# Two-layer graph network kernel: node activations recomputed in the last stage, edge activations kept on chip

## The chip, the cores and the metric

The kernel runs on one core of one Trainium2 chip. The metric is the device time of one execution in microseconds (us), as the median of several runs; lower is better. A tensor tile here is 128 partitions by 512 float32 values, 256 KB.

## What is computed

The reference has N = 50000 nodes and E = 25000 edges, all feature vectors 128 wide. Shortened:

```python
h = relu(layernorm(x))                                   # layer 0
msg = relu(concat(h[src], h[dst], w) @ W1 + b1) @ W2 + b2
agg = segment_max(msg, dst)                              # 0 where a node has no edge
x = x + relu(concat(h, agg) @ U1 + c1) @ U2 + c2
h = relu(layernorm(x))                                   # layer 1, self loops added
dinv = rsqrt(deg)
agg = segment_sum((h @ W)[src] * dinv[src] * dinv[dst], dst) + bias
a = where(agg >= 0, agg, 0.01 * agg)
y = (a - mean(a)) * rsqrt(var(a) + 1e-5) * gamma + beta  # mean and variance over all nodes
x = x + y
```

The mean and variance of layer 1 need every row of `a` before the first row of `y` can be formed. So the activations `a` have to be stored, kept, or formed a second time.

## The kernel before

The edges are sorted by destination and cut into 49 groups of 512 (`EG` = 49, `G` = 512), the nodes into 98 tiles of 512 (`NG` = 98, the last one overlapping). One **step** handles one group of edges and two tiles of nodes; this triple is called a tile number i here, 0 to 48. Nodes without an edge are finished by the node path; the rows of nodes with edges are computed on the edge path and scattered over them by an indirect DMA. There are, behind a short setup, three stages, each a block of five instruction streams (POOL, SP, DVE, ACT, PE) that meet only in semaphores, with a barrier between blocks:

- **Stage 1** (lines 632 to 1041): gather x rows, layer 0, layer norm 1. It writes the new x of the nodes (`x1_d`) and of the edges' nodes (`xe_d`), and the normalised, rectified rows (`h_d`, with the edge rows scattered over it). DVE's `finish` (L713 to L733) forms from the variance the factor `rs1` and the offset `nb1` of each node row; ACT's `node_h` (L861) applies them.
- **Stage 2** (L1067 to L1258): layer 1 up to the activation. POOL gathers `h_d` rows by source, four indirect DMAs a tile (L1074). SP loads four kinds of tiles (L1084 to L1092), five DMAs. PE transposes and multiplies by `wg` (L1224, L1232, L1242, L1255), DVE scans over the edges (L1104), takes the leaky maximum (L1115) and the statistics (L1120). The activations of the first 36 tile numbers, two node tiles (`zn`) and one edge tile (`zr`) each, are stored by ACT's queue into `act_d` and `acte_d` (`store_nodes`, L1185, and `store_edges`, L1179); those of the last `KEPT` = 13 stay on chip, in tiles found by `kept_tile`.
- **Stage 3** (L1286 to L1415): scale and shift, transpose back, add x. For each of three tiles a step, SP loads the stored activation (L1320, not for the last 13) and the x rows (L1323), ACT applies the affine (L1396), PE transposes with four 128x128 products (L1412), DVE adds the x rows out of PSUM (L1373). ACT's queue stores the two node tiles (L1388). POOL's `scatter` copies the put indices (L1291), waits for DVE's sum and for the two stores, and issues four indirect DMAs of the edge tile `hn` into the output (L1301).

Within a stage the order of the work is the order in which each engine's `step` function is written: `steps` unrolls the first 4 steps, runs a hardware loop of 4 steps a turn up to tile 35, and unrolls the last 13. A step of one engine works on different tile numbers at once: `back(n, i, k, h)` is tile i - n. `wait` is a semaphore wait; `hold`, used on POOL and at times on DVE, is a wait followed by an instruction that raises a counter (L251):

```python
def hold(eng, signal, value):
    if not isinstance(value, int) or value > 0:
        eng.wait_ge(signal, value)
        eng.sem_inc(s_held, 1)
```

Buffers are rings; a number behind a name (`xg3`) is its place in the ring. The scatter of tile i - 4 must have landed before DVE may write tile i into the same `hn` (`o_put`).

## Time and profile before

| what | us |
|---|---|
| median of 3 runs (lowest to highest) | 1598.87 (1597.38 to 1599.94) |
| the profiled execution's own time | 1591.98 |
| its span, first to last instruction | 1590.4 |
| busy: PE, DVE, ACT, POOL | 1126.2, 1082.5, 942.0, 1036.2 |
| mean granted TensorE clock, share of 2.4 GHz | 0.838 |
| moved by DMA | 360.81 MB |

Names of engines in the profile: PE is TensorE's matmuls, PEld its weight loads, DVE VectorE, ACT ScalarE, POOL GpSimd, SP SyncE. An engine's name with a q (SPq, ACTq) stands for what it issues, DMAs among it. A timeline row gives start, duration, engine, line, operation, output and inputs by the program's names, a count, and in brackets the engine's idle time just before with what ended it. A window row gives for its stretch its length and then the busy time (and number of instructions) of PE, PEld, DVE, ACT and POOL, the granted clock (1.00 is 2.4 GHz, 0.50 is 1.2 GHz), the share of time in which the 16 DMA engines were busy, and GB/s. Durations of neighbouring instructions of one engine overlap, so the distance from start to start is what one costs in a row of them.

### The profile page before, as it was taken

How to read it: one execution, taken by the hardware profiler on the slowest of the kernel's cores; microseconds unless marked ns; L12 is line 12 of the kernel's file. 1: busy time of each engine (PE TensorE's matmuls, PEld its weight loads, DVE VectorE, ACT ScalarE, POOL GpSimd, SP SyncE). 2: the span in 40 equal slices, each digit the busy share in tenths (PEclk: the TensorE clock that was granted, in tenths of full speed). 3: DMA queues.
4: the chain of work that ended last, by engine and by line, in shares of the span. 5: the costliest groups of instructions: out<-in, count | busy, mean ns of one | idle time of the engine just before them, and what ended most of it. 6: DMA issues, size and time to landing. Idle time of an engine off the chain costs nothing. (4 is left out here: it accounts for less than half of the span.)

```text
span 1590.4 us, 27327 instructions
## 1 busy us (share of the span) xinstructions
PE 1126.2 (71%) x4920; PEld 710.9 (45%) x4920; DVE 1082.5 (68%) x4433; ACT 942.0 (59%) x1963; POOL 1036.2 (65%) x1044
## 2 busy tenths in 40 slices
PE   0198888888888887888888548888898565444440
PEld 0054454554554454454554335555666333333330
DVE  1679888888888878888887538888899732322320
ACT  0178877777777777777777525555565444333330
POOL 0657777776767777676774467777877166666665
PEclk9999998898898898899899869999999755555555
DMA  1345655555646656556654369999997699998761
GB/s 42 99 145 180 196 161 183 193 160 197 186 160 193 193 163 196 187 166 188 199 164 165 145 207 359 370 372 366 369 359 256 227 403 405 359 372 301 233 215 41
DMA packets 202381, 360.81 MB, mean 227 GB/s; under 512 B 36274, under 2 KB 40761, under 8 KB 202259
## 3 DMA queue, kind: packets, MB, share of 16 engines
q1 hardware_dynamic: 118119, 210.11, 38.7%
q10 hardware_dynamic: 52714, 93.02, 15.8%
q0 software_dynamic: 31456, 56.81, 12.4%
q14 instruction: 78, 0.64, 0.1%
q8 instruction: 14, 0.23, 0.1%
HBM read 210.06 MB, written 157.81 MB: 231 GB/s over the span
## 5 line engine op out<-in xcount | busy, mean ns | idle before, releaser
L297 POOL DMA_INDIRECT xg<-in_x,get_idx x392 | 403.2, 1029 | 220.3 <-issue 172.9
L1074 POOL DMA_INDIRECT xg<-h_d,get_idx x196 | 234.0, 1194 | 80.5 <-issue 70.2
L1301 POOL DMA_INDIRECT out_x<-hn,put_idx x196 | 190.8, 973 | 132.8 <-issue 98.4
L643 POOL DMA_INDIRECT h_d<-he,put_idx x196 | 194.6, 993 | 93.0 <-issue 53.9
L1373 DVE TENSOR_TENSOR hn<-bank,xg 128x512 f32<-128x512 f32 x49 | 33.9, 691 | 189.5 <-DMA out_x<-hn,put_idx 176.7
L900 ACT ACTIVATE hn<-xn,nb,rs 128x128 f32<-128x128 f32 x392 | 160.5, 485 | 0.0
L872 ACT ACTIVATE h1n<-x1n,nb,rs 128x128 f32<-128x128 f32 x392 | 155.5, 481 | 1.8 <-DVE nb L722 1.8
L1019 PE MATMUL bank<-ident,xg 128*128 128x128 f32 x196 | 50.9, 410 | 135.6 <-ACT hg L900 124.3
L1242 PE MATMUL bank<-ident,xg 128*128 128x128 f32 x392 | 81.4, 290 | 74.0 <-ACT xg L1189 74.0
L1007 PE MATMUL bank<-tn,u1a 128*128 128x512 f32 x196 | 123.0, 760 | 0.0
L1206 ACT ACTIVATE hn<-bank,biasc 128x512 f32<-128x512 f32 x98 | 67.3, 687 | 84.2 <-PE bank L1255 84.2
L972 PE MATMUL bank<-u,zn 128*128 128x128 f32 x784 | 113.5, 288 | 0.0
L1412 PE MATMUL bank<-ident,ze 128*128 128x128 f32 x196 | 52.6, 423 | 78.5 <-DVE hn L1373 66.7
L750 DVE TENSOR_TENSOR x1n<-bank,xn 128x512 f32<-128x512 f32 x98 | 67.5, 690 | 55.4 <-PE bank L972 32.1
L972 PEld LDWEIGHTS bank<-u,zn 128*128 128x128 f32 x784 | 94.8, 191 | 22.2 <-issue 22.2
L1412 PE MATMUL bank<-ident,hs 128*128 128x128 f32 x196 | 52.6, 421 | 73.1 <-ACT hs L1396 70.9
L1242 PEld LDWEIGHTS bank<-ident,xg 128*128 128x128 f32 x392 | 60.6, 195 | 83.8 <-ACT xg L1189 71.2
L1019 PEld LDWEIGHTS bank<-ident,xg 128*128 128x128 f32 x196 | 33.0, 205 | 144.9 <-issue 123.9
L1255 PE MATMUL bank<-tn,wg 128*128 128x512 f32 x196 | 93.1, 598 | 0.2 <-ACT tn L1198 0.2
L1396 ACT ACTIVATE hs<-hd,shift,scale 128x512 f32<-128x512 f32 x36 | 29.2, 812 | 101.0 <-PE bank L1412 50.9
L900 ACT ACTIVATE hg<-xg,nb,rs 128x128 f32<-128x128 f32 x196 | 80.1, 481 | 0.6 <-DVE nb L801 0.5
L785 DVE BATCH_NORM_STATS2 st<-xn 128x6 f32<-128x128 f32 x392 | 79.8, 276 | 0.0
(211 smaller groups left out, 2814.5 us busy)
## 6 DMA issues: line engine op xcount, KB each, us to landing
xn<-in_x SPq DMA_DIRECT2D x98, 256.0 KB, 3.3
x_d<-x1n SPq DMA_DIRECT2D x98, 256.0 KB
h_d<-h1n ACTq DMA_DIRECT2D x98, 256.0 KB, 2.0
h1n<-h_d SPq DMA_DIRECT2D x98, 256.0 KB, 5.7
out_x<-zn ACTq DMA_DIRECT2D x98, 256.0 KB
act_d<-zn ACTq DMA_DIRECT2D x72, 256.0 KB
keepb<-pen_d SPq DMA_DIRECT2D x49, 256.0 KB, 5.4
xe_d<-xe SPq DMA_DIRECT2D x49, 256.0 KB, 4.6
```

What stands on the lines that cost most here:

```text
L297: g.indirect_dma_start(out=xg[k][:, j * D:(j + 1) * D], out_offset=None, in_=x[:, :], in_offset=bass.IndirectOffsetOnAxis(ap=get_idx[k][:, ...
L643: g.indirect_dma_start(out=h_d[:, :], in_=he[k][:, j * D:(j + 1) * D], out_offset=bass.IndirectOffsetOnAxis(ap=put_idx[k][:, j:j + 1], axi ...
L872: last = s.activation(h1n[k4][:, row], x1n[k4][:, row], ACT.Relu, bias=nb1[k2][:, m:m + 1], scale=rs1[k2][:, J + m:J + m + 1])
L900: last = s.activation(to[:, j * D:(j + 1) * D], of[:, j * D:(j + 1) * D], ACT.Identity, bias=nb0[k % 2][:, m:m + 1], scale=rs0[k % 2][:, J ...
L972: last = mm(to[:, j * D:(j + 1) * D], of[:, j * P:(j + 1) * P], u2[:, :], start=False, stop=j == J - 1)
L1007: mm((BN, BM)[d][:, :], u1a[:, :], tn[d][:, :], start=True, stop=True).then_inc(a_npre, 1)
L1019: last = tr(BT[n][:, j * P:(j + 1) * P], tile[:, j * D:(j + 1) * D], ident[:, :])
L1074: g.indirect_dma_start(out=xg[k][:, j * D:(j + 1) * D], out_offset=None, in_=h_d[:, :], in_offset=bass.IndirectOffsetOnAxis(ap=get_idx[k][ ...
L1242: mm(to, xg[k][:, row], ident[:, :], start=True, stop=False)
L1255: mm(BN[d][:, :], wg[:, :], tn[d][:, :], start=True, stop=True).then_inc(b_nw, 1)
L1301: g.indirect_dma_start(out=out[:, :], in_=hn[k][:, j * D:(j + 1) * D], out_offset=bass.IndirectOffsetOnAxis(ap=put_idx[k][:, j:j + 1], axi ...
L1412: last = tr(bank[(3 * k + n) % 6][:, j * D:(j + 1) * D], oy[n][k % 2][:, j * P:(j + 1) * P], ident[:, :])
```

## The change

Stage 3 no longer reads node activations. It already loads the x rows of a node tile; from them it forms again the normalised rows, the product with `wg`, the bias and the leaky maximum, and goes on as before. For this, stage 1 saves the two factors of every node row (16 values a partition and tile) into `ln_t`. All 49 edge tiles stay on chip, in `acte`, for which the temporary tiles of stage 1 give their space. The stores of stage 2 and the activation loads of stage 3 are gone. The stores of the output move from ACT's queue to SP's, where they alternate with the loads of x rows, and each pair counts on one semaphore, so POOL's `scatter` has one `hold` for them instead of two. The cut diff:

```diff
-        act_d = nc.dram_tensor("act_d", (NG * P, G), F32, kind="Internal").ap()
+        ln_t = sb("ln_t", [P, EG * 4 * J])
...
                 def edge_relu(i, k, h):
+                    wait(dve, a_nb1, i + 1)
+                    v.tensor_copy(ln_t[:, cols(i, 4 * J)], rs1[k % 2][:, J:5 * J]).then_inc(a_ln, 1)
                     wait(dve, a_hq, i + 1)
...
-        spare = xn + xe + x1n
-        kept = spare + [sb(f"kept{n}", [P, G]) for n in range(3 * KEPT - len(spare))]
+        acte_loop = sb("acte", [P, LOOP_END * G])
+        acte_rest = [sb(f"acte{n}", [P, G]) for n in range(EG - LOOP_END)]
...
-                    if there(back(2, i, k, h)[0]) and not kept_tile(back(2, i, k, h)[0], 0):
-                        store_nodes(*back(2, i, k, h))
-                        store_edges(*back(2, i, k, h))
...
             @block.gpsimd
-                    for d in range(2):
-                        hold(g, o_st[2 * (k % 2) + d], 16 * fill2(k, h) + 16)
+                    hold(g, o_st[k % 2], 32 * fill2(k, h) + 32)
...
             @block.sync
                 def step(i, k, h):
-                    for n in range(3):
-                        if not kept_tile(i, n):
-                            wait(sp, o_y, 3 * (i - 4) + n + 1)
-                            a = block_rows(act_d, 2 * i + n) if n < 2 else block_rows(acte_d, i)
-                            sp.dma_start(oa[n][k][:, :], a).then_inc(o_ld[n][k], 16)
-                        wait(sp, o_sum, 3 * (i - 4) + n + 1)
-                        r = rows(x1_d, 2 * i + n, D) if n < 2 else block_rows(xe_d, i)
-                        sp.dma_start(ox[n][k][:, :], r).then_inc(o_ld[n][k], 16)
+                    for d in range(2):
+                        if there(back(4, i, k, h)[0]):
+                            store(*back(4, i, k, h), d)
+                        sp.dma_start(ox[2 * k + d], rows(x1_d, 2 * i + d, D)).then_inc(o_x[k], 16)
+                    wait(sp, o_sum, 3 * (i - 4) + 3)
+                    sp.dma_start(oxe[k][:, :], block_rows(xe_d, i)).then_inc(o_xe[k], 16)
...
             @block.vector
+                def node_rows(i, k, h):
+                    k2 = k % 2
+                    v.tensor_copy(ln[k2][:, :], ln_t[:, cols(i, 4 * J)]).then_inc(o_ln, 1)
+                    wait(dve, o_x[k], 32 * h + 32)
+                    wait(dve, o_ln, i + 1)
+                    for d in range(2):
+                        wait(dve, o_t, 2 * (i - 2) + d + 1)
+                        for j in range(J):
+                            row, m = slice(j * D, (j + 1) * D), J * d + j
+                            last = v.tensor_scalar(hr[2 * k2 + d][:, row], ox[2 * k + d][:, row], ln[k2][:, m:m + 1],
+                                                   ln[k2][:, 2 * J + m:2 * J + m + 1], ALU.mult, ALU.add)
+                        last.then_inc(o_r, 1)
+                def leaky(i, k, h):
+                    for d in range(2):
+                        wait(dve, o_u, 2 * i + d + 1)
+                        v.scalar_tensor_tensor(out=ua[d][:, :], in0=ua[d][:, :], scalar=SLOPE, in1=ua[d][:, :],
+                                               op0=ALU.mult, op1=ALU.max).then_inc(o_a, 1)
                 def step(i, k, h):
+                    if there(back(1, i, k, h)[0]):
+                        leaky(*back(1, i, k, h))
+                    if there(back(2, i, k, h)[0]):
+                        add_rows(*back(2, i, k, h))
+                    if there(back(-1, i, k, h)[0]):
+                        node_rows(*back(-1, i, k, h))
...
             @block.scalar
+                def hidden(i, k, h):
+                    for d in range(2):
+                        wait(act, o_t, 2 * i + d + 1)
+                        wait(act, o_w, 2 * (i - 1) + d + 1)
+                        s.activation(tn[d][:, :], BT[d][:, :], ACT.Relu).then_inc(o_h, 1)
+                def biased(i, k, h):
+                    for d in range(2):
+                        wait(act, o_w, 2 * i + d + 1)
+                        wait(act, o_y, 2 * (i - 1) + d + 1)
+                        s.activation(ua[d][:, :], BM[d][:, :], ACT.Identity, bias=biasc[:, :]).then_inc(o_u, 1)
+                def outputs(i, k, h):
+                    wait(act, o_tr, 3 * (i - 2) + 3)
+                    affine(oy[2][k % 2], acte(i)).then_inc(o_ye, 1)
+                    for d in range(2):
+                        wait(act, o_a, 2 * i + d + 1)
+                        affine(oy[d][k % 2], ua[d][:, :]).then_inc(o_y, 1)
                 def step(i, k, h):
+                    if there(back(1, i, k, h)[0]):
+                        biased(*back(1, i, k, h))
+                    if there(i):
+                        hidden(i, k, h)
+                    if there(back(1, i, k, h)[0]):
+                        outputs(*back(1, i, k, h))
...
             @block.tensor
                 def step(i, k, h):
+                    for n in range(3):
+                        if there(back(2, i, k, h)[0]):
+                            backward(*back(2, i, k, h), n)
+                        if there(i) and n < 2:
+                            forward(i, k, n)
+                    if there(i):
+                        for d in range(2):
+                            times_w(i, d)
```

Here `add_rows` holds the three additions of before, `affine` is the activation with scale and shift, `backward` the four transposes of before, `forward` four transposes of the rows `hr` into the PSUM bank `BT[n]`, and `times_w` one product of `wg` with `tn[d]` into `BM[d]`.

The order in which the engines run shows it at three places. In **stage 1 on DVE**, between the moments of one tile (`BN_AGGR mv`) and the rectification of the edge rows (`he`), before:

```order
L730 TENSOR_SCALAR he<-xe,mv,rse 128x128 x3
L737 TENSOR_SCALAR he<-he 128x512 [waits a_hq]
L760 BN_STATS st<-xe 128x6 [waits a_ne,a_ge]
L760 BN_STATS st<-xe 128x6 x3
L760 BN_STATS st<-x1n 128x6 x8
```

and now:

```order
L727 TENSOR_SCALAR he<-xe,mv,rse 128x128 x3
L734 COPY ln_t<-rs 128x16 [waits a_nb1]
L736 TENSOR_SCALAR he<-he 128x512 [waits a_hq]
L759 BN_STATS st<-xe 128x6 [waits a_ne,a_ge]
L759 BN_STATS st<-xe 128x6 x3
L759 BN_STATS st<-x1n 128x6 x8
```

One copy is new, and `rs` now also holds the offsets. In **stage 3 on DVE**, one unrolled step before (the second pair of semaphores is the loads'):

```order
L1373 TENSOR_TENSOR zn<-bank,h1n 128x512 [waits o_st2,o_ld0_3,o_tr]
L1373 TENSOR_TENSOR zn<-bank,he 128x512 [waits o_st3,o_ld1_3,o_tr]
L1373 TENSOR_TENSOR hn<-bank,xg 128x512 [waits o_ld2_3,o_tr]
```

and now:

```order
L1360 SCALAR_TENSOR_TENSOR ms<-ms 128x512 [waits o_u] x2
L1374 TENSOR_TENSOR zn<-bank,xg 128x512 [waits o_tr] x2
L1374 TENSOR_TENSOR hn<-bank,he 128x512 [waits o_xe1,o_tr]
L1346 COPY ln<-ln_t 128x16
L1353 TENSOR_SCALAR h1n<-xg,ln 128x128 [waits o_t,o_ln,o_x0]
L1353 TENSOR_SCALAR h1n<-xg,ln 128x128 x3
L1353 TENSOR_SCALAR h1n<-xg,ln 128x128 [waits o_t]
L1353 TENSOR_SCALAR h1n<-xg,ln 128x128 x3
```

The three additions now stand between the leaky maximum of the tile one younger (`ms`) and the copy and eight instructions that form the rows of the tile three younger (`h1n`). In **stage 3 on POOL**, in the loop, before:

```order
L250 ISA
L1295 UNCONDITIONAL_BRANCH [waits o_keep]
L250 ISA
L1301 DMA out_x<-hn,put_idx 50000x128 [waits o_st0,o_st1]
L1301 DMA out_x<-hn,put_idx 50000x128 x3
```

and now:

```order
L247 ISA
L1266 UNCONDITIONAL_BRANCH [waits o_keep]
L247 ISA
L1271 DMA out_x<-hn,put_idx 50000x128 [waits o_st0]
L1271 DMA out_x<-hn,put_idx 50000x128 x3
```

The first of a tile's four scatters waits for one semaphore of the stores in place of two. (The branch and `o_keep` belong to a case that these inputs do not enter.)

## Rows read from the trace of the kernel before

**Rows 1.** Busy time of each engine by stage: 1, 2 (two parts), 3
```profile
60.00:924.00 864.00, 702.26 (x2842) 412.49 (x2842) 692.58 (x3770) 653.55 (x1519) 585.93 (x577) 0.90 0.55 174
924.00:1175.00 251.00, 208.69 (x1134) 145.11 (x1134) 202.75 (x333) 131.68 (x223) 189.18 (x160) 0.96 1.00 356
1175.00:1247.00 72.00, 62.33 (x338) 42.53 (x336) 67.59 (x109) 42.75 (x72) 44.85 (x37) 0.99 0.68 226
1266.00:1500.00 234.00, 116.38 (x457) 84.02 (x455) 71.33 (x112) 87.58 (x115) 147.45 (x181) 0.52 0.97 352
```

**Rows 2.** The chain of work that ended last, by line (page, part 4)
```profile
POOL out_x L1301 7%; DMA out_x<-zn 1%; DMA out_x<-hn,put_idx 1%; POOL put_idx L1291 1%; DVE moments L1341 0%; POOLq L1301 0%; POOLq L251 0%; POOLq L250 0%; PE bank L1412 0%; DVE zn L1373 0%; POOLq L1295 0%; POOLq L1291 0%; ACT hs L1396 0%; POOLq L259 0%; DVEq L245 0%
```

**Rows 3.** POOL's timeline in stage 3: scatters of tiles 0, 15 and 48
```profile
1266.59 1.04 POOL L1301 DMA_INDIRECT out_x<-hn,put_idx  x1 [18.74 <-DVE zn L1373]
...
1363.08 0.98 POOL L1301 DMA_INDIRECT out_x<-hn,put_idx  x1 [1.40 <-issue]
...
1579.96 0.97 POOL L1301 DMA_INDIRECT out_x<-hn,put_idx  x1 [0.30 <-issue]
```

**Rows 4.** Two pieces of the chain between two tiles' scatters
```profile
1511.65 0.02 POOLq L251
1511.67 0.08 issue
```

**Rows 5.** POOL's timeline in stage 2: first gathers of tiles 0, 40, 43, then the last
```profile
925.22 1.04 POOL L1074 DMA_INDIRECT xg<-h_d,get_idx  x1 [8.97 <-DVE get_idx L1098]
...
1175.88 1.70 POOL L1074 DMA_INDIRECT xg<-h_d,get_idx  x1 [0.30 <-issue]
...
1193.72 1.50 POOL L1074 DMA_INDIRECT xg<-h_d,get_idx  x1 [0.30 <-issue]
...
1229.25 1.56 POOL L1074 DMA_INDIRECT xg<-h_d,get_idx  x1 [0.30 <-issue]
```

**Rows 6.** DVE's timeline in stage 2: the scans of two tiles, two apart
```profile
1185.23 1.27 DVE L1104 TENSOR_TENSOR_SCAN scan<-keepb,scan,bank 128x512 f32<-128x512 f32 x1
...
1196.12 1.27 DVE L1104 TENSOR_TENSOR_SCAN scan<-keepb,scan,bank 128x512 f32<-128x512 f32 x1
```

**Rows 7.** PE's timeline in stage 2: two products with wg, eight transposes
```profile
1101.59 1.88 PE L1255 MATMUL bank<-tn,wg 128*128 128x512 f32 x4
...
1104.17 1.04 PE L1232 MATMUL bank<-ident,h1n 128*128 128x128 f32 x8
```

**Rows 8.** PE at line 1255: count, shortest/median/longest in ns, first and last start
```profile
L1255 PE MATMUL bank<-tn,wg x196: 592/592/1061, 941.7 to 1241.4; 128*128 128x512 f32 x196
```

**Rows 9.** DVE's durations: four TENSOR_SCALARs, two leaky operations, an addition out of PSUM
```profile
501.94 1.11 DVE L730 TENSOR_SCALAR he<-xe,mv,rse 128x128 f32<-128x128 f32 x4
...
1210.14 1.27 DVE L1115 SCALAR_TENSOR_TENSOR kept<-hn 128x512 f32<-128x512 f32 x2
...
1260.01 0.69 DVE L1373 TENSOR_TENSOR zn<-bank,he 128x512 f32<-128x512 f32 x1
```

**Rows 10.** ACT's durations: two relus out of PSUM, an output's affine
```profile
1099.56 1.06 ACT L1198 ACTIVATE tn<-bank 128x512 f32<-128x512 f32 x2
...
1254.81 0.81 ACT L1396 ACTIVATE hs<-hd,shift,scale 128x512 f32<-128x512 f32 x1 [0.89 <-DVE shift L1360]
```

**Rows 11.** DVE in a step of stage 1: copy, and idle stretch
```profile
501.87 0.17 DVE L726 COPY put_idx<-put_t 128x4 int32 x1
...
510.39 0.69 DVE L742 TENSOR_TENSOR xe<-bank,xg 128x512 f32<-128x512 f32 x1 [1.06 <-PE bank L972]
```

**Rows 12.** The coefficient's last instruction, ahead of stage 3's first tile
```profile
1254.62 0.16 DVE L1360 TENSOR_TENSOR shift<-betac,prod 128x1 f32<-128x1 f32 x1
```

**Rows 13.** DMA issues (page, part 6): stage 1's node stores
```profile
h_d<-h1n ACTq DMA_DIRECT2D x98, 256.0 KB, 2.0
```

**Rows 14.** Stage 1: a DVE TENSOR_SCALAR group beside a scatter of POOL
```profile
508.19 1.14 DVE L805 TENSOR_SCALAR xg<-xg,mv,rs 128x128 f32<-128x128 f32 x4
...
508.30 0.98 POOL L643 DMA_INDIRECT h_d<-he,put_idx  x1 [0.30 <-issue]
```

More of the change, by code:

```diff
@@ L65, in gnn_kernel @@
     assert EQ == EFULL + 1 and EREST > 1
-    KEPT = 13
+    LOOP_END = EG - 13
     NOWHERE = 2 * N
@@ L1274, in gnn_kernel @@
         NALL = N + NE
-        oa = [hd, ms + scan, keepb]
-        ox = [h1n, he, [tile[:, 0:G] for tile in xg]]
-        def loaded(i, h):
-            return 32 * h + 32 if not kept_tile(i, 0) else 16 * ((EG - KEPT) // 4 + h + 1)
-        oy = [hs, hg, ze]
+        BT, BM, BY = bank[0:2], bank[2:4], bank[4:8]
+        ox = [xg[n // 2][:, (n % 2) * G:(n % 2 + 1) * G] for n in range(8)]
+        oxe = he
+        hr = h1n
+        ua = ms
+        oy = [scan, keepb[0:2], ze]
         oo = zn
+        ln = [sb(f"ln{n}", [P, 4 * J]) for n in range(2)]
         with nc.Block() as block:
@@ L1376, in _ @@
+                node_rows(0, 0, 0)
+                steps(dve, EG, step, 4, EG - LOOP_END)
+                for i in range(EG, EG + 2):
+                    step(i, i % 4, i // 4)
             @block.scalar
@@ L1380, in _ @@
                 act.wait_ge(o_coef, 1)
-                def store(i, k, h):
-                    for n in range(2):
-                        k4 = 2 * (k % 2) + n
-                        wait(act, o_sum, 3 * i + n + 1)
-                        if isinstance(i, int) and 2 * i + n == NG - 1:
-                            act.wait_ge(o_st[k4 - 1], 16 * (fill2(k, h) + 1))
-                        act.dma_start(rows(out, 2 * i + n, D), oo[k4][:, :]).then_inc(o_st[k4], 16)
+                def hidden(i, k, h):
[3 more added lines that the diff above has]
+                        s.activation(tn[d][:, :], BT[d][:, :], ACT.Relu).then_inc(o_h, 1)
@@ new lines, in biased, with affine @@
+                def biased(i, k, h):
[3 more added lines that the diff above has]
+                        s.activation(ua[d][:, :], BM[d][:, :], ACT.Identity, bias=biasc[:, :]).then_inc(o_u, 1)
+                def affine(to, of):
+                    return s.activation(to[:, :], of, ACT.Identity, bias=small["shift"][:, :],
+                                        scale=small["scale"][:, :])
@@ L1390, in step @@
                 def step(i, k, h):
                     for n in range(3):
-                        y = oy[n][k % 2]
-                        if not kept_tile(i, n):
-                            wait(act, o_ld[n][k], loaded(i, h))
-                        wait(act, o_tr, 3 * (i - 2) + n + 1)
-                        s.activation(y[:, :], (kept_tile(i, n) or oa[n][k])[:, :], ACT.Identity, bias=small["shift"][:, :],
-                                     scale=small["scale"][:, :]).then_inc(o_y, 1)
@@ L1418 @@
+                        if there(i) and n < 2:
+                            forward(i, k, n)
+                    if there(i):
+                        for d in range(2):
+                            times_w(i, d)
+                steps(pe, EG, step, 4, EG - LOOP_END)
+                for i in range(EG, EG + 2):
+                    step(i, i % 4, i // 4)
 _INPUTS = ["x", "src", "dst", "edge_weight", "L0_gnn_W1", "L0_gnn_b1", "L0_gnn_W2", "L0_gnn_b2", "L0_gnn_U1",
```

162 lines of the change are left out of this document (78 added, 84 removed).

## The prediction

> **What bounds the kernel now.** I read the busy time by stage first, since the three stages have different limits [rows 1]. In stage 1 (60 to 924 us) no engine is full: PE 702.3, DVE 692.6, ACT 653.6 of 864 us, DMA busy 0.55. In stage 2, while it stores (924 to 1175), the DMA engines are busy all the time (1.00); behind 1175, where the stores have ended, 0.68, and PE is at full clock. In stage 3 (1266 to 1500) DMA is again at 0.97, but PE (half clock, 0.52), DVE and ACT are half idle, and POOL is busy only 147 of 234 us. Which of them sets the end is in the chain of waits: its line is POOL's scatter, with the sequencer's pieces around it; the waits for DMA are 1% each [rows 2]. So a full DMA system is not what ends stage 3. POOL's scatters give its pace: tile 0 starts at 1266.59, tile 15 at 1363.08, so 96.49 / 15 = 6.43 us a tile, and the last scatter is issued at 1579.96 [rows 3]. In stage 2 the gathers give the pace: tile 0 at 925.22, tile 40 at 1175.88, thus 250.66 / 40 = 6.27 us a tile; the last 36 issues, from there to 1229.25, are 35 distances in 53.37 us, 6.10 us a tile, though nothing is stored any more. The issue at 1175.88 takes 1.70 us where the first took 1.04: POOL is held up in the issue itself [rows 5]. DVE, when it need not wait, takes (1196.12 - 1185.23) / 2 = 5.45 us [rows 6].
>
> **Stage 1.** Added: one copy of 128x16 a step on DVE. The nearest row is a copy of 128x4 with 0.17 us; 49 of them make 8.3 us. DVE idles 1.06 us waiting for PE in the step shown [rows 11], but not in every step. I take a quarter, **+2** (bounds 0 and +8.3). If the cover were gone, the whole 8.3 would count. The wait on `a_nb1` stands ten DVE instructions behind what it waits for: nothing.
>
> **Stage 2.** Removed: 36 x 3 stores of 256 KB, three of nine such loads' worth a tile (five loads, four gathers of 64 KB, three stores). On ACT's queue that also removes three issues a step; ACT is busy 131.7 of 251 us [rows 1], so they are worth nothing. What the bytes are worth is bounded by rows: nothing, if POOL's issue stays at its 6.27; (6.27 - 5.45) x 40 = 33 us, if DVE becomes the bound. Between them lies the part that ran without stores: 6.10 by its gathers [rows 5], which would be 7 us. Its first three tiles, 1175.88 to 1193.72, took 5.95 us each, though, and the rest, 23 distances in 35.53 us, 6.18 [rows 5]. I take 5.95 for the 40 tiles, since they follow on a loop whose rings were full, as they will be: (6.27 - 5.95) x 40 = **-13**. The leaky maximum into `acte` has the shape of the one before: nothing. Next in line behind POOL is DVE.
>
> **Stage 3, start.** Before, the coefficients are there at 1254.8 [rows 12] and POOL starts at 1266.6 [rows 3]: 11.8 us. Now, from the coefficients: copy, its wait and eight TENSOR_SCALARs of 128x128 on DVE, 2.2 + 0.4 = 2.6 (4 take 1.11 [rows 9]); the last four transposes of tile 0, 0.5 at full clock [rows 7], 0.9 with the clock at half as it is now, to 3.5; two products, each 0.94 at full clock [rows 7], 1.7 at half (1061 against 592 ns [rows 8]), to 6.9; in parallel to ACT's bias the transposes of tile 1 and their second relu, to 9.4; three affines, 2.3 spaced, to 11.7; the biases of tile 1 and its leaky maximum, which DVE has ahead of the additions, 2.1, to 13.8; three additions of some 0.6 to 0.7 [rows 9], to 15.7. The second store goes out just before and lands 2.0 us later at the least, the median of such stores in a DMA system that is half full [rows 13], so with the issues themselves the first scatter is at about 18.3, **+6.5**. Bounds: +3 at full clock; +11 if a store takes 7 us, about what was left of the 11.8 us before, once three affines, a transposition and an addition are taken off (4.4).
>
> **Stage 3, pace.** POOL keeps its four issues, copy and waits, less one `hold`. A wait and its counter cost 0.02 + 0.08 us in the chain [rows 4], where POOL does nothing else; 49 x 0.09 = **-4.4** (bounds 0 and -6). So POOL needs 6.34 a tile. The other engines' work a tile, at the rows' durations:
> - DVE: eight TENSOR_SCALARs 2.2, leaky maxima 1.3, additions 1.9 to 2.1 [rows 9], the copy and its own wait 0.4 [rows 11]: 5.9. Before: 2.1.
> - ACT: two relus 1.06, three affines 2.4, two biases at no more than an affine's 0.81 [rows 10]: 5.1.
> - PE: 8 + 12 transposes at 1.04 / 8 = 0.13, 2.6, two products 1.88 [rows 7]: 4.5 at full clock. Before: 12 transposes.
> - DMA: six tile loads' worth where nine were: 1.5 MB in 6.34 us, 248 GB/s, below the 356 that it moves in stage 2 [rows 1].
> - SP: five issues, each after the sum of four tiles before; the store stands ahead of the load into the same `xg`, both after the same sum, so nothing is queued behind a wait that it does not need. A load has about one step until `node_rows` wants it.
>
> All are under 6.34, so the removed loads give nothing here, and the added work costs nothing beyond the start. The cover is thinnest on DVE: 0.4 us a tile. If it is gone, each 0.1 us costs 4.9 us.
>
> **The clock.** Stage 3 ran at 0.52 [rows 1]. At half clock PE would need 1061 / 592 x 4.5 = 8.1 us a tile [rows 7, 8]: more than POOL's 6.34. But a PE with 8.1 us of work in 6.34 has no pause, and in stage 2, at 62.3 busy of 72 us, the clock is 0.99 [rows 1]. I count on full clock with dips.
>
> **Sum.** +2 - 13 + 6.5 - 4.4 = -9 us on the profiled execution's 1591.98 us (span 1590.4), thus 1583. The median shown is 6.9 us above that execution, so **1590 us**.
>
> **Rivals.**
> - *DVE chain (slower).* In stage 3 the tile now goes DVE, PE, ACT, PE, ACT, DVE, ACT, PE, DVE. If those waits open gaps on DVE as in stage 1, where it is busy 80% of a time in which no engine is full [rows 1], its 5.9 become 7.3 us, and stage 3 is 49 x 0.96 = 47 us longer, +38 in all: 1637. It decides from 6.34 + 9 / 49 = 6.52 us a tile on. Half of that gap gives 1613. For it: 0.4 us of slack. Against it: each stream works on other tiles at once, and stage 2 kept DVE at 67.6 of 72 us with as many hand-overs. Chance 0.19.
> - *Cold PE (slower).* The clock stays at half, 8.1 us a tile: 49 x 1.76 = 86, +77: 1676. Against it: above. Chance 0.05.
> - *Stage 2 gains all.* POOL's hold-ups vanish with the stores, DVE bounds at 5.45: -33 in place of -13: 1570. For it: DMA falls from 1.00 to below 0.7. Against it: even without stores the gathers took 5.95 to 6.18 [rows 5]. Chance 0.13.
> - *The stores were hidden.* POOL stays at 6.27: 1603. For it: 6.10 without any store. Chance 0.11.
> - *The lock.* POOL's issues would each wait for a TENSOR_SCALAR of DVE, which now has eight a tile beside POOL's four issues. If each issue waits for one, 0.28 us, a tile takes 6.34 + 1.1 = 7.4 and stage 3 is 54 us longer: 1644. Against it: a scatter in stage 1 that lies wholly beside four TENSOR_SCALARs of DVE takes 0.98 us, 0.30 after the one ahead [rows 14], no more than those of stage 3, beside an idle DVE [rows 3]. Chance 0.03. The Trainium skill, "SBUF — State Buffer", section "Who interferes with whom", says that a VectorE tensor_scalar in a two-port mode locks the port pair shared with GpSimd for its whole length, and that descriptors written by GpSimd then wait; by that rule the change would lose here. The row does not agree: the issue beside those instructions is no longer than its usual 0.97 to 1.04.
>
> The forecast has 0.49.
>
> **Range and chances.** About 0.2%, 3.2 us, is what can be told from no change. Of the forecast's case (1578 to 1602 by the bounds of its terms) 0.41 of 0.49 lies below 1595.7, and with the full gain of stage 2 that is 0.54; a small chain effect on top of a good stage 2 adds 0.02: faster 0.56. Within 0.2%: 0.05 of the forecast, 0.05 of hidden stores, 0.03 of the chain: 0.13. Slower: the rest, 0.31. The range reaches down to 1563 (full gain and +3 at the start) and up to 1618 (half of the chain's gap), and leaves out about 0.2.
>
> **What would show it.** In the profile after: stage 2 shorter by 13 us with its gathers at 5.95 us a tile and DMA under 0.8; the first scatter 18 us after the `shift` instruction; scatters of one tile to the next 6.34 us apart, with POOL's idle time ended by its own issue; PE's clock near 1.0 there; DVE near 90% busy. It is wrong if POOL's idle time ahead of a tile's first scatter is ended by DVE's addition (the chain), if PE stays at 0.5, if POOL's issues grow beyond 1.0 us in stage 3, or if the gathers stay at 6.27.

## The result, and the profile after

The changed kernel takes 1629.08 us (median of 4 runs, 1623.78 to 1635.99) against 1598.12 us (4 runs, 1592.15 to 1599.94): ratio 1.0206, 95% interval 1.0176 to 1.0236. It is 31 us slower; the forecast was 1590 us, 8 us faster, and the measured time is outside the forecast's range. The profiled execution took 1629.49 us, its span is 1627.9 us, and it moved 304.22 MB by DMA where 360.81 were moved before.

Busy time by engine (page, part 1):

```profile
PE 1233.1 (76%) x5508; PEld 770.8 (47%) x5508; DVE 1254.6 (77%) x5021; ACT 1050.0 (64%) x2159; POOL 1086.0 (67%) x1044
```

POOL has as many instructions as before (1044) and is busy 50 us longer. Busy time in windows, as [rows 1]: stage 2 in two parts, then stage 3, and last stage 3 from its first scatter to its last:

```profile
926.00:1175.00 249.00, 214.25 (x1124) 153.84 (x1125) 199.82 (x330) 131.21 (x221) 199.04 (x157) 0.90 0.78 248
1175.00:1254.00 79.00, 64.75 (x347) 43.72 (x345) 69.83 (x113) 43.60 (x74) 50.91 (x39) 1.00 0.63 197
1266.00:1500.00 234.00, 174.56 (x853) 116.38 (x852) 188.17 (x493) 158.50 (x249) 148.85 (x155) 0.89 0.67 212
1280.00:1617.00 337.00, 227.64 (x1108) 152.04 (x1106) 249.26 (x641) 206.82 (x323) 227.03 (x243) 0.86 0.64 205
```

The DMA share fell as foretold, from 1.00 to 0.78 in stage 2 and from 0.97 to 0.67 in stage 3, and the granted clock rose in stage 3 from 0.52 to 0.89. No engine is full: DVE, the busiest, has 249.26 of 337 us in stage 3. Yet both stages are longer. POOL's timeline gives the four corners, which stand against [rows 3, 5]: first and last gather, first and last scatter, and the coefficients' last instruction on DVE, against [rows 12]:

```profile
927.32 1.04 POOL L1073 DMA_INDIRECT xg<-h_d,get_idx  x1 [8.97 <-DVE get_idx L1097]
...
1235.67 1.85 POOL L1073 DMA_INDIRECT xg<-h_d,get_idx  x1 [0.30 <-issue]
...
1280.27 1.04 POOL L1271 DMA_INDIRECT out_x<-hn,put_idx  x1 [25.44 <-DMA out_x<-zn]
...
1617.48 0.97 POOL L1271 DMA_INDIRECT out_x<-hn,put_idx  x1 [0.30 <-issue]
```

```profile
1261.59 0.16 DVE L1341 TENSOR_TENSOR shift<-betac,prod 128x1 f32<-128x1 f32 x1
```

| piece, us | before | after | difference | forecast |
|---|---|---|---|---|
| start to first gather | 925.2 | 927.3 | +2.1 | +2 |
| first to last gather | 304.0 | 308.4 | +4.4 | -13 |
| last gather to first scatter | 37.3 | 44.6 | +7.3 | +6.5 |
| first to last scatter | 313.4 | 337.2 | +23.8 | -4.4 |

Together that is +37.6, the difference of the two spans (1627.9 - 1590.4 = 37.5). The medians are 31 apart: the profiled execution of the kernel before, at 1591.98 us, was 6 us faster than its median. The two steps that rest on POOL's pace are wrong by 17 and by 28 us, and both show the same thing in the groups of POOL by line. First the two groups before, then the same two after:

```profile
L1074 POOL DMA_INDIRECT xg<-h_d,get_idx x196 | 234.0, 1194 | 80.5 <-issue 70.2
L1301 POOL DMA_INDIRECT out_x<-hn,put_idx x196 | 190.8, 973 | 132.8 <-issue 98.4
...
L1073 POOL DMA_INDIRECT xg<-h_d,get_idx x196 | 250.0, 1275 | 69.2 <-issue 59.9 <-DVE get_idx L1097 9.3
L1271 POOL DMA_INDIRECT out_x<-hn,put_idx x196 | 216.8, 1106 | 135.4 <-issue 92.5 <-DMA out_x<-zn 28.1 <-DVE zn L1374 12.3
```

It is the issues themselves that take longer (250.0 us for 234.0, 216.8 for 190.8), not the waits between them (69.2 for 80.5, 135.4 for 132.8). One by one, they are not all a little longer. Most take 0.97 to 1.00 us, some take 1.2 to 3 us. POOL's timeline in stage 3 (columns as before: start, duration):

```profile
1361.59 0.98 POOL L1271 DMA_INDIRECT out_x<-hn,put_idx  x1 [1.38 <-issue]
1362.87 0.99 POOL L1271 DMA_INDIRECT out_x<-hn,put_idx  x1 [0.30 <-issue]
1364.16 2.19 POOL L1271 DMA_INDIRECT out_x<-hn,put_idx  x1 [0.30 <-issue]
1366.66 0.97 POOL L1271 DMA_INDIRECT out_x<-hn,put_idx  x1 [0.30 <-issue]
```

and DVE's beside it:

```profile
1361.35 0.69 DVE L1374 TENSOR_TENSOR hn<-bank,he 128x512 f32<-128x512 f32 x1 [0.99 <-PE bank L1448]
...
1362.16 2.14 DVE L1353 TENSOR_SCALAR h1n<-xg,ln 128x128 f32<-128x128 f32 x8
1364.22 1.29 DVE L1360 SCALAR_TENSOR_TENSOR ms<-ms 128x512 f32<-128x512 f32 x2
1365.42 1.28 DVE L1374 TENSOR_TENSOR zn<-bank,xg 128x512 f32<-128x512 f32 x2
```

The issue at 1362.87 lies wholly beside eight TENSOR_SCALARs and takes 0.99. The one at 1364.16 lies beside the two leaky maxima of line 1360, ends at 1366.35, 0.84 us after the end of the second of them (1365.51), and takes 2.19. So it is with all of them. The table counts issues over 1.15 us (durations rounded to 0.01 us), what they take above 1.0 us each, and how many of them end 0.80 to 0.90 us after the end of a DVE instruction of the line named:

| kernel, stage | long issues of 196 | above 1.0 us each, us | ends follow |
|---|---|---|---|
| before, 2 | 61 | 37.5 | 40 the product `ze` (L1112), 21 the leaky maximum (L1115) |
| before, 3 | 0 | 0 | |
| after, 2 | 58 | 54.0 | 36 the leaky maximum (L1114), 22 `ze` (L1111) |
| after, 3 | 31 | 23.9 | 31 the leaky maximum (L1360) |

These lines have one thing in common: both tensor inputs lie in SBUF (the leaky maximum reads the same tile twice). The additions (L1374) are as long, 0.69 us, read one input from PSUM, and hold nothing up. It was to be seen before the change too. POOL's timeline in stage 2 of the kernel before:

```profile
1104.39 0.99 POOL L1074 DMA_INDIRECT xg<-h_d,get_idx  x1 [0.30 <-issue]
1105.69 1.93 POOL L1074 DMA_INDIRECT xg<-h_d,get_idx  x1 [0.31 <-issue]
```

and DVE's:

```profile
1104.88 1.27 DVE L1115 SCALAR_TENSOR_TENSOR zn<-hn 128x512 f32<-128x512 f32 x2
1106.06 0.69 DVE L1112 TENSOR_TENSOR ze<-scan,hd 128x512 f32<-128x512 f32 x1
```

`ze` ends at 1106.75, the issue at 1107.62, 0.87 later. This gave the theory: **an indirect-DMA issue of POOL that meets a DVE instruction with two SBUF inputs is held until some 0.85 us after it.** By this theory the leaky maximum that the change adds to stage 3 brings the holds to a stage in which POOL has no slack, and in stage 2 the holds, not the bytes, kept the gathers at their pace. The rivals: the issues are long because DMA, PE and ACT are busier; or the chain of hand-overs paces stage 3 and the long issues are a symptom.

### The profile page after: what moved, and what is told of

Read it like the earlier page. It is cut to its first block and busy times, and to the rows that moved or that the text cites. A ratio compares the mean times of both kernels' runs of the same rounds, so it can differ in the third digit from the quotient of the medians.

```text
span 1627.9 us, 29135 instructions
## 1 busy us (share of the span) xinstructions
PE 1233.1 (76%) x5508; PEld 770.8 (47%) x5508; DVE 1254.6 (77%) x5021; ACT 1050.0 (64%) x2159; POOL 1086.0 (67%) x1044
## 2 busy tenths in 40 slices
DMA packets 171281, 304.22 MB, mean 187 GB/s; under 512 B 32818, under 2 KB 37305, under 8 KB 171155
## 5 line engine op out<-in xcount | busy, mean ns | idle before, releaser
L294 POOL DMA_INDIRECT xg<-in_x,get_idx x392 | 409.4, 1044 | 216.3 <-issue 169.9
L1271 POOL DMA_INDIRECT out_x<-hn,put_idx x196 | 216.8, 1106 | 135.4 <-issue 92.5
L1073 POOL DMA_INDIRECT xg<-h_d,get_idx x196 | 250.0, 1275 | 69.2 <-issue 59.9
L871 ACT ACTIVATE h1n<-x1n,rs 128x128 f32<-128x128 f32 x392 | 155.5, 481 | 1.8 <-DVE rs L719 1.8
L1433 PE MATMUL bank<-ident,h1n 128*128 128x128 f32 x392 | 73.0, 317 | 92.6 <-DVE h1n L1353 92.2
L1006 PE MATMUL bank<-tn,u1a 128*128 128x512 f32 x196 | 130.1, 801 | 0.0
L1398 ACT ACTIVATE tn<-bank 128x512 f32<-128x512 f32 x98 | 58.4, 598 | 101.4 <-PE bank L1433 101.3
L749 DVE TENSOR_TENSOR x1n<-bank,xn 128x512 f32<-128x512 f32 x98 | 67.2, 691 | 56.5 <-PE bank L971 31.6
L1353 DVE TENSOR_SCALAR h1n<-xg,ln 128x128 f32<-128x128 f32 x392 | 106.7, 367 | 3.2 <-DMA xg<-x_d 0.4
L1439 PE MATMUL bank<-tn,wg 128*128 128x512 f32 x196 | 104.8, 662 | 0.4 <-ACT tn L1398 0.4
L1433 PEld LDWEIGHTS bank<-ident,h1n 128*128 128x128 f32 x392 | 50.2, 160 | 108.6 <-DVE h1n L1353 96.2
L1225 PE MATMUL bank<-tn,wg 128*128 128x512 f32 x196 | 98.3, 626 | 0.3 <-ACT tn L1175 0.3
L1374 DVE TENSOR_TENSOR hn<-bank,he 128x512 f32<-128x512 f32 x49 | 33.8, 690 | 62.7 <-DMA out_x<-hn,put_idx 31.6
```

Source lines behind the costliest of these rows:

```text
L294: g.indirect_dma_start(out=xg[k][:, j * D:(j + 1) * D], out_offset=None, in_=x[:, :], in_offset=bass.IndirectOffsetOnAxis(ap=get_idx[k][:, ...
L871: last = s.activation(h1n[k4][:, row], x1n[k4][:, row], ACT.Relu, bias=rs1[k2][:, 3 * J + m:3 * J + m + 1], scale=rs1[k2][:, J + m:J + m + 1])
L1006: mm((BN, BM)[d][:, :], u1a[:, :], tn[d][:, :], start=True, stop=True).then_inc(a_npre, 1)
L1073: g.indirect_dma_start(out=xg[k][:, j * D:(j + 1) * D], out_offset=None, in_=h_d[:, :], in_offset=bass.IndirectOffsetOnAxis(ap=get_idx[k][ ...
L1271: g.indirect_dma_start(out=out[:, :], in_=hn[k][:, j * D:(j + 1) * D], out_offset=bass.IndirectOffsetOnAxis(ap=put_idx[k][:, j:j + 1], axi ...
L1353: last = v.tensor_scalar(hr[2 * k2 + d][:, row], ox[2 * k + d][:, row], ln[k2][:, m:m + 1], ln[k2][:, 2 * J + m:2 * J + m + 1], ALU.mult, ...
```

## The experiments

All of these kernels keep the number of gathers and scatters and their data. The diffs are cut to the lines that matter, and the results stand in one table at the end of the section. A "long" issue is one over 1.15 us.

### The leaky maximum of stage 3 with one input from PSUM

ACT still copies the product `BM` out of PSUM, but scaled by 0.01 (`sbias` is the bias times 0.01). DVE takes the larger of that copy and of `BM` plus bias, read from PSUM. The result is the same function; only where one operand is read differs. PE's next product into `BM` now has to wait for DVE instead of ACT.

```diff
-  v.scalar_tensor_tensor(out=ua[d][:, :], in0=ua[d][:, :], scalar=SLOPE, in1=ua[d][:, :],
-                         op0=ALU.mult, op1=ALU.max).then_inc(o_a, 1)
+  v.scalar_tensor_tensor(out=ua[d][:, :], in0=BM[d][:, :], scalar=biasc[:, :], in1=ua[d][:, :],
+                         op0=ALU.add, op1=ALU.max).then_inc(o_a, 1)
...
-  s.activation(ua[d][:, :], BM[d][:, :], ACT.Identity, bias=biasc[:, :]).then_inc(o_u, 1)
+  s.activation(ua[d][:, :], BM[d][:, :], ACT.Identity, bias=sbias[:, :], scale=SLOPE).then_inc(o_u, 1)
...
-  wait(pe, o_u, 2 * (i - 1) + d + 1)
+  wait(pe, o_a, 2 * (i - 1) + d + 1)
```

> The changed kernel, with one thing other: in stage 3 the leaky maximum reads one operand from PSUM (the product BM, plus the bias) and one from SBUF (ACT's scaled copy), in place of the same SBUF tile twice. The number and the shapes of the instructions on every engine stay. Theory (an issue of POOL that overlaps a DVE instruction with two SBUF inputs is held until about 0.85 us after that instruction's end): the 31 long scatter issues of stage 3 vanish, L1271's mean falls from 1.11 to about 0.98 us, the kernel takes 15 to 25 us less than the changed one, about 1606. Rival 1 (the scatters are long because more engines and the DMA system are busy at once): mean stays near 1.10, time within 5 us of 1629. Rival 2 (the hand-overs DVE, PE, ACT set the pace of stage 3, not POOL's issues): the mean falls but the time stays at 1629, or grows, since the product's second transposition now waits for DVE. Stage 2 stays as it is in all cases (58 of 196 gathers long).

Measured: 1600.01 us, 29 less than the changed kernel, where 15 to 25 were expected. The groups of POOL by line in this kernel:

```profile
L1075 POOL DMA_INDIRECT xg<-h_d,get_idx x196 | 247.4, 1262 | 69.9 <-issue 61.0 <-DVE get_idx L1099 9.0
...
L1273 POOL DMA_INDIRECT out_x<-hn,put_idx x196 | 191.7, 978 | 135.6 <-issue 72.4 <-DMA out_x<-zn 31.0 <-DVE zn L1376 29.5
```

Scatters: mean 978 ns, none over 1.15 us; from first to last 310.4 us, 26.8 less than in the changed kernel, and POOL's scatters are busy 25.1 us less. Stage 2, untouched, stays as it was (55 long, 307.3 us). An issue beside the new form, POOL and then DVE:

```profile
1366.53 0.98 POOL L1273 DMA_INDIRECT out_x<-hn,put_idx  x1 [0.30 <-issue]
```

```profile
1367.06 1.40 DVE L1362 SCALAR_TENSOR_TENSOR ms<-bank,biasc,ms 128x512 f32<-128x512 f32 x2
```

The pair is a little slower (1.40 us for 1.29) and starts inside the issue, which takes 0.98 all the same. DMA is busier (0.77 in 1300 to 1500 us where it was 0.69), so load is not what stretches the issues; and the hand-overs, one of them made longer, run at 6.39 us a tile (306.5 us from the first scatter of tile 0 to that of tile 48; 333.4 in the changed kernel). Both rivals fall for stage 3.

### The leaky maxima of stage 2 in the same form

The same edit for the edge and node tiles of stage 2, with ACT's copy and PE's wait altered as before; stage 3 as changed.

```diff
-  def leaky(to, of):
-      return v.scalar_tensor_tensor(out=to, in0=of[:, :], scalar=SLOPE, in1=of[:, :],
-                                    op0=ALU.mult, op1=ALU.max)
+  def leaky(to, of, raw):
+      return v.scalar_tensor_tensor(out=to, in0=raw[:, :], scalar=biasc[:, :], in1=of[:, :],
+                                    op0=ALU.add, op1=ALU.max)
```

> The changed kernel, with the leaky maxima of stage 2 (edges and nodes) reading one operand from PSUM and one from SBUF; the product ze still has two SBUF inputs, and stage 3 is as changed. Theory: a good part of the 58 long gather issues of stage 2 (54 us above 1.0 us each) goes, those that overlap ze stay; L1073's mean falls from 1.28 to 1.05 to 1.15 us and stage 2 (308 us from first to last gather) gets shorter by 10 to 25 us, to DVE's own pace of 5.5 to 5.9 us a tile. Rival (gathers are long because DMA queues are full or bytes move): mean stays at 1.28, stage 2 stays at 308.

Measured: 1598.12 us, 31 less than the changed kernel. The gathers' mean is 1.07 us; 38 long ones are left, all behind `ze`, 14.7 us in sum; first to last gather takes 272.7 us. That is more than expected (35.7 us, not 10 to 25). With the window of stage 2 (columns as in [rows 1]) it is plain what bounds it now:

```profile
960.00:1160.00 200.00, 198.10 (x1078) 134.03 (x1077) 199.56 (x322) 126.93 (x215) 154.03 (x143) 1.00 0.87 281
```

DVE is busy 199.56 of 200 us. From the first gather of tile 0 to that of tile 48 it is 268.4 us, 5.59 us a tile, near the 5.45 taken from [rows 6] for a DVE that need not wait.

### Both, and the scan's even tiles in PSUM

Both edits, and the scan of even tiles writes PSUM bank 7, so that `ze` of an even tile reads one input there; that of an odd tile still has two in SBUF.

```diff
+  scan_b = [bank[7], scan[1]]
...
-  v.tensor_tensor(ze[k % 2][:, :], scan[k % 2][:, :], hd[k][:, :], ALU.mult).then_inc(b_wd, 1)
+  v.tensor_tensor(ze[k % 2][:, :], scan_b[k % 2][:, :], hd[k][:, :], ALU.mult).then_inc(b_wd, 1)
```

> Both edits on the changed kernel, and the scan of even tiles written to a PSUM bank, so that ze of even tiles has one SBUF input. Theory: gather mean near 1.05 to 1.1 us, scatter mean near 0.98; stage 2 at 270 to 290 us, stage 3 some 20 us shorter: 1565 to 1595 us, below both kernels. Rival 1 (DVE's or PE's chain bounds stage 2 at about 6.2 anyway): not below 1600. Rival 2 (load, not instruction form): 1625 to 1640.

Measured: 1566.39 us (4 runs, 1564.94 to 1570.03), ratio to the kernel before 0.9812 (0.9793 to 0.9831): **the version that beats both**. POOL's groups by line:

```profile
L1076 POOL DMA_INDIRECT xg<-h_d,get_idx x196 | 196.9, 1004 | 85.6 <-issue 70.4 <-DVE get_idx L1100 15.2
L1274 POOL DMA_INDIRECT out_x<-hn,put_idx x196 | 191.3, 976 | 135.0 <-issue 68.0 <-DVE zn L1377 35.3 <-DMA out_x<-zn 30.3
```

Gathers take 272.5 us, scatters 310.0. Stage 2 gained nothing over the previous kernel (272.7), though 34 more issues became short: with DVE full, POOL's holds are hidden.

### The kernel before, with stage 2 freed and its stores kept

The same stage 2, in the kernel before the change: all stores and loads remain.

> The kernel before, all stores and reloads kept, with stage 2 as in the run with all leaky maxima in PSUM form (leaky maxima and the even tiles' scan). It asks what bounded stage 2 before. Theory A (POOL's held issues alone, 61 of 196 long, 37.5 us): gather mean from 1.19 to 1.05, stage 2 shorter by 15 to 30 us, as without stores: about 1570 to 1583. Theory B (the issues were held, but DMA at 1.00 stands right behind: nine tiles' worth at 356 GB/s is 6.3 us a tile): the mean falls, POOL waits for its buffers instead, the time stays within 5 us of 1598.

Measured: 1592.14 us, ratio 0.9969 (0.9957 to 0.9981). One long gather is left; first to last takes 297.5 us, 6.5 less than before. In the six executions profiled with this stage 2 unaltered (the kernel before and the five with dummies, below) it took 302.8 to 306.2 us. Its window of stage 2:

```profile
960.00:1160.00 200.00, 173.01 (x951) 119.35 (x950) 179.50 (x284) 112.57 (x191) 125.57 (x126) 1.00 1.04 374
```

The DMA engines are busy all the time, at 374 GB/s, and no engine is full (DVE 179.50). At that rate nine tiles' worth, 2.36 MB, takes 6.3 us, and the gathers go at 6.21 us a tile (tile 0 to 40). This bears out theory B: POOL's idle time ahead of its gathers grew from 80.5 to 111.6 us, and the gain, 5.4 us against the 1597.49 measured beside it for the kernel before, is just over the 5 that it allowed. (The expectation took its 6.3 us from 356 GB/s, which would give 6.6.) Together the four kernels separate the two limits of stage 2, in us from first to last gather:

| | stores kept | stores gone |
|---|---|---|
| issues held by DVE | 304.0 (before) | 308.4 (changed) |
| issues free | 297.5 | 272.5 |

Taking the stores away is worth 25 us where the issues are free, and nothing where they are held: there the stage even got 4 us longer (307.3 and 308.4 us in the two kernels that have it so, outside the 302.8 to 306.2 of before). Why was not tried; the long issues sum to 54.0 us above 1.0 each in place of 37.5, but in the kernel with eight dummies (below) they sum to 47.5 in a stage of 302.8 us, so that sum alone does not tell.

### Idle DVE time of stage 3 filled with chosen instructions

The kernel before, where DVE is idle for most of stage 3, plus instructions whose results nothing uses. So nothing else of the change is present. Two SCALAR_TENSOR_TENSORs a step in the form of the changed kernel:

```diff
+  for d in range(2):
+      wait(dve, o_d, 2 * (i - 1) + d + 1)
+      v.scalar_tensor_tensor(out=zr[d][:, :], in0=tn[d][:, :], scalar=SLOPE, in1=tn[d][:, :],
+                             op0=ALU.mult, op1=ALU.max).then_inc(o_d, 1)
```

> The kernel before, plus in each step of stage 3 two SCALAR_TENSOR_TENSORs of 128x512 on DVE with both inputs in SBUF (the same tile twice, as the changed kernel's leaky maximum); their results go to a scratch tile and nothing uses them. DVE has 2.1 of 6.4 us a tile to do there, so that they fill idle time. Theory: as in the changed kernel about 15% of the scatter issues get long and end 0.85 us after such an instruction; L1301's mean grows from 0.97 to about 1.08 to 1.15 us, the time by 15 to 25 us. Rival (the long issues come from the changed kernel's other work): mean 0.97, time within 3 us of the kernel before.

The same with `in0=bank[6]`, a PSUM bank:

> The same as the dummy pair with two SBUF inputs, but one input lies in PSUM. Theory: no long issues, mean 0.97, time within 3 us of the kernel before. Rival (any DVE instruction of that length holds POOL): as with two SBUF inputs, mean above 1.08, 15 to 25 us slower.

Eight TENSOR_SCALARs of 128x128 in their place:

> The kernel before, plus in each step of stage 3 eight TENSOR_SCALARs of 128x128 (float32, SBUF to SBUF) on DVE whose results nothing uses: the form of the changed kernel's TENSOR_SCALARs there. The rival of the prediction (a TENSOR_SCALAR locks the port shared with GpSimd) expects issues longer by up to 0.28 us each, mean 1.1 or more, and up to 50 us more. Theory: no long issues, mean 0.97 to 1.0, time within 3 us of the kernel before.

Measured, by the groups of POOL by line in the three kernels, in this order:

```profile
L1302 POOL DMA_INDIRECT out_x<-hn,put_idx x196 | 199.5, 1018 | 132.7 <-issue 89.4 <-DVE zn L1374 32.0 <-DMA out_x<-zn 11.4
```

```profile
L1302 POOL DMA_INDIRECT out_x<-hn,put_idx x196 | 190.8, 973 | 133.1 <-issue 78.4 <-DVE zn L1374 41.9 <-DMA out_x<-zn 12.9
```

```profile
L1302 POOL DMA_INDIRECT out_x<-hn,put_idx x196 | 192.0, 980 | 133.6 <-issue 81.2 <-DVE zn L1374 43.9 <-DMA out_x<-zn 8.5
```

Two SBUF inputs: ratio 1.0072 (1.0055 to 1.0089), 11 us slower, 19 long issues; in direction as the theory has it, in size half of it (mean 1018 ns where 1080 to 1150 were expected). One input in PSUM: 1.0002 (0.9990 to 1.0014), no issue above 1.04 us, with instructions that take as long on DVE (0.68 us each in both kernels). Eight TENSOR_SCALARs: 1.0004 (0.9995 to 1.0014), none above 1.08 us. So of two instructions equally long the one with both inputs in SBUF holds issues and the one with an input in PSUM does not. One held issue, POOL and then DVE, in the kernel with two SBUF inputs:

```profile
1343.50 1.49 POOL L1302 DMA_INDIRECT out_x<-hn,put_idx  x1 [0.30 <-issue]
```

```profile
1342.86 1.28 DVE L1377 SCALAR_TENSOR_TENSOR zr<-tn 128x512 f32<-128x512 f32 x2
```

The pair ends at 1344.14, the issue at 1344.99, 0.85 later.

### A wide TENSOR_SCALAR, and four instructions with two SBUF inputs

The same place again, with two TENSOR_SCALARs of 128x512 (one input, no PSUM), and with four of the SCALAR_TENSOR_TENSORs.

```diff
+      v.tensor_scalar(zr[d][:, :], tn[d][:, :], SLOPE, None, ALU.mult).then_inc(o_d, 1)
```

> The kernel before, plus in each step of stage 3 two TENSOR_SCALARs of 128x512 (float32, one input, SBUF to SBUF) on DVE whose results nothing uses: as long a stretch of one DVE instruction as the dummy SCALAR_TENSOR_TENSORs had (or near it), but with a single input. Theory (two SBUF inputs hold POOL, neither the length nor a TENSOR_SCALAR as such): no issue over 1.15 us, mean 0.97 to 0.98, time within 3 us of the kernel before. Rival (a TENSOR_SCALAR holds POOL, but the 128x128 ones were too short to show): issues of 1.2 us and more that end at a fixed distance from such an instruction, mean above 1.0.

> The kernel before, plus in each step of stage 3 four SCALAR_TENSOR_TENSORs of 128x512 with both inputs in SBUF (two gave 19 long issues, 6.9 us above 1.0 each, and +11 us). DVE then has about 4.8 of 6.4 us a tile to do. Theory: the longer DVE's row of such instructions, the more issues fall into it and the longer each is held: 40 to 80 long issues, 25 to 60 us above 1.0 each, and 20 to 60 us over the kernel before. Rival (the +11 us came from DVE being late for the additions, not from held issues): long issues stay near 19 and the time grows with DVE's waits only.

Measured, first the wide TENSOR_SCALAR, then the four, POOL's scatters by line:

```profile
L1302 POOL DMA_INDIRECT out_x<-hn,put_idx x196 | 193.6, 988 | 133.0 <-issue 82.8 <-DVE zn L1374 39.0 <-DMA out_x<-zn 11.2
```

```profile
L1302 POOL DMA_INDIRECT out_x<-hn,put_idx x196 | 206.0, 1051 | 133.7 <-issue 78.7 <-DVE zn L1374 46.6 <-DMA out_x<-zn 8.4
```

The wide TENSOR_SCALAR is not free: ratio 1.0034 (1.0016 to 1.0052), and the mean is 988 ns. Of its issues 16 are above 1.05 us, one of them at 1.21, and all 16 end 0.83 to 0.86 us after the end of a wide TENSOR_SCALAR. The longest, POOL and then DVE (a pair; its first instruction ends at 1283.30, 0.85 us before the issue does):

```profile
1282.94 1.21 POOL L1302 DMA_INDIRECT out_x<-hn,put_idx  x1 [0.30 <-issue]
```

```profile
1282.88 0.75 DVE L1377 TENSOR_SCALAR zr<-tn 128x512 f32<-128x512 f32 x2
```

So the expectation of no effect missed, and the theory's "two SBUF inputs" was too narrow: this form holds an issue in the same way. It costs less because it is shorter, 0.42 us where the other takes 0.68. The mean grew by 15 ns, 2.8 us in all; the rest of the 5 us was not explained. Four with two SBUF inputs: ratio 1.0135 (1.0119 to 1.0152), 38 long issues, 13.0 us above 1.0 each, 21 us slower; twice the dose has about twice the effect. The time is at the lower edge of what was expected, the count just under it, the sum of the holds at half of it. None took over 1.51 us, while in the changed kernel's stage 3 issues took up to 2.19 us.

### Which issues are held

Many issues overlap such an instruction and are not held: in the changed kernel's stage 3, 68 of 196 overlap a leaky maximum, and 32 of these take longer than 1.15 us (31 after rounding). The start times in the kept traces tell them apart. What counts, in the main, is whether the DVE instruction is already running when the issue starts:

| the issue starts | stages looked at | held |
|---|---|---|
| in one with two SBUF inputs that has 0.15 us or more left | before 2; after 2 and 3; stage 3 with two and with four dummies | 70 of 70; 63 of 64 and 23 of 23; 32 of 34 and 48 of 50 |
| up to 0.13 us ahead of one with two SBUF inputs | the same | 6 of 27; 0 of 6 and 14 of 17; 0 of 5 and 0 of 9 |
| more than 0.13 us ahead of one with two SBUF inputs | the same | 0 of 173 |
| in a dummy with one input in PSUM, 0.2 us or more left | stage 3 | 0 of 38 |
| in a wide TENSOR_SCALAR, 0.2 us or more left | stage 3 | 17 of 17 |
| in a narrow TENSOR_SCALAR, 0.2 us or more left | stage 3 with eight dummies | 4 of 14 |

In the five exceptions of the first row the DVE instruction had started at most 0.03 us ahead of the issue and took 0.73 to 0.75 us itself, so there it was DVE that was slowed. A held issue ends 0.83 to 0.88 us after the end of that instruction, or of one that follows it closely. So the price of a hold is set by how much of the instruction is left when the issue starts, and an instruction of 0.34 us, as a narrow TENSOR_SCALAR is, has little to give: its four held issues took 1.05 to 1.08 us.

### The runs together

| kernel | us | ratio to before (95%) | gathers, us | scatters, us | long gathers, scatters |
|---|---|---|---|---|---|
| before, profiled | | | 304.0 | 313.4 | 61, 0 |
| changed | 1629.08 | 1.0206 (1.0176 to 1.0236) | 308.4 | 337.2 | 58, 31 |
| stage 3 freed | 1600.01 | 1.0015 (1.0000 to 1.0030) | 307.3 | 310.4 | 55, 0 |
| stage 2 freed, but `ze` | 1598.12 | 1.0002 (0.9986 to 1.0018) | 272.7 | 337.8 | 38, 29 |
| both freed | 1566.39 | 0.9812 (0.9793 to 0.9831) | 272.5 | 310.0 | 4, 0 |
| before, stage 2 freed | 1592.14 | 0.9969 (0.9957 to 0.9981) | 297.5 | 313.8 | 1, 0 |
| before + two, two SBUF inputs | 1608.82 | 1.0072 (1.0055 to 1.0089) | 303.6 | 324.7 | 59, 19 |
| before + two, one from PSUM | 1597.00 | 1.0002 (0.9990 to 1.0014) | 304.0 | 313.4 | 61, 0 |
| before + eight narrow TENSOR_SCALARs | 1599.17 | 1.0004 (0.9995 to 1.0014) | 302.8 | 314.9 | 61, 0 |
| before + two wide TENSOR_SCALARs | 1601.33 | 1.0034 (1.0016 to 1.0052) | 304.4 | 316.9 | 59, 1 |
| before + four, two SBUF inputs | 1617.63 | 1.0135 (1.0119 to 1.0152) | 306.2 | 333.3 | 62, 38 |

## Why the prediction was wrong

**Stage 1, +2:** +2.1, but the agreement is luck. Over all profiled executions, stage 2's first gather comes at 925.2 to 930.8 us in the seven whose stage 1 is that of before and at 923.3 to 927.3 us in the four with the added copy. No run shows that the copy costs anything.

**Stage 3, start, +6.5:** from the coefficients to the first scatter, forecast at 18.3 us, it took 18.7 (1261.59 to 1280.27). The step stands, with two small errors that cancel: the additions ended 14.6 us after the coefficients, not 15.7, and from the issue of the second store (1276.34) to the scatter it was 3.9 us where store and issues were given 2.6.

**Stage 2, -13, failed in its sign: +4.4.** The prediction saw that the issue at 1175.88 took 1.70 us and read it rightly as POOL being held up in the issue itself [rows 5], but then priced the hold as if bytes or full rings made it, and took 5.95, the pace of three tiles between two such issues, as the pace without stores. The 1.50, 1.56 and 1.70 of [rows 5] lie behind 1175, where nothing is stored. Putting DVE's timeline beside them would have shown what they end with. The rival "stage 2 gains all" had nearly the right pace for a stage without stores (5.59 us a tile measured, bound by DVE, for 5.45), but only once the issues are free, which the change does not do; "the stores were hidden" was right in the time of the stage (POOL stays at its pace) and is the rival that this stage bore out, with the hold as its cause.

**Stage 3, pace, -4.4, failed: +23.8.** The step that failed is that POOL keeps its work. Its instructions are the same, but what they take depends on what DVE runs when they start: their mean went from 973 to 1106 ns, 26 us in 196 issues. The costs counted for DVE, ACT and PE were sound: with the leaky maximum in its other form, tiles 0 to 15 go at 6.38 us each (6.43 before, forecast 6.34), and first to last scatter takes 3.0 us less than before, of the 4.4 forecast. The leaky maxima were priced as 1.3 us of DVE's slack and nothing else. Two of the signs that the prediction itself named for being wrong appeared: issues beyond 1.0 us in stage 3, and gathers that did not come below 6.27 us a tile (6.33). In the changed kernel, held scatters come back on DVE as well: its third addition idles 31.6 us for scatters that have not landed (1.6 us with the other form).

**The rivals.** "The lock", at 0.03, had the right place and engine, and the wrong form of instruction. A TENSOR_SCALAR of 128x128 holds few issues and for less than 0.1 us (mean 980 ns beside eight a step), in keeping with [rows 14]. But that row was taken to clear DVE as a whole, and it cleared one form. "The DVE chain" gave a time near the measured one (1613 to 1637), but not by its mechanism: the same chain, with one hand-over made longer, keeps 6.39 us a tile. The clock was counted right in the main: it came back from 0.52 to 0.89, short of 1.0.

The Trainium skill, "SBUF — State Buffer", section "Who interferes with whom", from which the prediction took the rule on tensor_scalar, also states that a VectorE instruction with two SBUF inputs contends with a GpSimd instruction that reads SBUF. The runs agree with that one, if an indirect-DMA issue counts as such an instruction: 19 long issues with two SBUF inputs, none with one. The prediction did not hold the added instructions against this rule. For a tensor_scalar in a two-port mode the section has the other engine fully blocked. The wide one agrees (17 of 17 issues held to its end and 0.84 to 0.85 us more); the narrow one mostly does not (4 of 14).

**What stays open.** A second instruction with two SBUF inputs that follows the first closely prolongs the hold in some places and not in others: it did in 6 of 6 cases in the changed kernel's stage 3 and in 53 of 59 in stage 2 of the two kernels, but with the two dummies in 0 of 11 and with the four in 0 of 38. Nor is it clear why 14 of the 17 issues that started up to 0.13 us ahead of a leaky maximum were held in that stage 3 and none of 14 in the two dummy kernels. Both are part of why two and four dummies cost less than was expected. That a shared read port is the cause is the Trainium skill's account; the runs show the form of the instruction and the time at which the issue ends, not the port.

## What to carry to other kernels

When a DMA-issuing engine paces a stage, look at the spread of its issue times and not only at their mean: a few long ones with a fixed distance to the end of another engine's instructions name what holds them. Before you add DVE work beside indirect DMAs of POOL, count its long instructions with both inputs in SBUF, and its wide TENSOR_SCALARs. An input left in PSUM by the product (with the scale folded into ACT's copy) freed 26.8 us in stage 3 and, with the stores gone, 35.7 us in stage 2; with the stores still there it was 6.5 us, as DMA stood right behind. And do not price the removal of bytes while another limit stands at the same pace: the same stores were worth nothing with the hold and 25 us without it.
